# Four expert sums in place of three in a mixture-of-experts block: the third closed at expert 15, the fourth at expert 27

### What is the reference?

```python
buf = jnp.zeros((E, CAP + 1, Hq), x.dtype).at[sorted_e, dest].set(x[tok])[:, :CAP]
g = jnp.einsum('ech,ehf->ecf', buf, w_gate)
u = jnp.einsum('ech,ehf->ecf', buf, w_up)
y = jnp.einsum('ecf,efh->ech', jax.nn.silu(g) * u, w_down)
out = jnp.zeros((T, Hq), x.dtype).at[tok].add(gath * wv[:, None])   # T = 16 * 128 tokens, 256 wide
sh = jax.nn.silu(x @ sw_gate) * (x @ sw_up) @ sw_down
out = out + jax.nn.sigmoid(x @ w_shared_gate) * sh
```

### What was edited?

A fourth table is allocated and zeroed. Experts 0 to 14 use tables 0, 1, 2 in turn, 15 to 26 tables 0, 1, 3, and 27 to 31 tables 0 and 1. Table 2 is loaded a pair per expert behind experts 16 to 23 and added behind experts 18 to 25. Table 3 uses the same slots; it is loaded, all eight pairs in a row, when the addition of expert 26 has landed. VectorE adds its first three pairs behind experts 29, 30 and 31, and the other five between the units of the shared expert that follow.

```diff
-CLOSE = 21
-FIRST_ADD = 24
+CLOSE = {2: 15, 3: 27}
+FIRST_LOAD, FIRST_ADD = 16, 18
...
-                for first in (14, 18, 10)]
+                for first in (14, 18, 10, 10)]
...
         def sum_of(e):
-            return e % 3 if e < CLOSE else (e - CLOSE) % 2
+            if e < CLOSE[2]:
+                return e % 3
+            return (0, 1, 3)[e % 3] if e < CLOSE[3] else (e - CLOSE[3]) % 2
+
+        def landed(a, i):
+            return fin_sem[min(a, 2)][i]
...
-                if e == FIRST_ADD - 2:
+                if e == FIRST_LOAD:
                     sp.wait_ge(add_sem[2], all_added(2))
-                if e >= FIRST_ADD - 2:
-                    load_pair(2, 2 * (e - FIRST_ADD + 2))
-                    load_pair(2, 2 * (e - FIRST_ADD + 2) + 1)
-            for i in range(4, 2 * G):
-                sp.wait_ge(s["e_yout"], FIRST_ADD + i - 3)
-                load_pair(2, i)
+                if e >= FIRST_LOAD:
+                    load_pair(2, e - FIRST_LOAD)
+            sp.wait_ge(add_sem[3], all_added(3))
+            for i in range(2 * G):
+                sp.wait_ge(s["sum2_used"], i + 1)
+                load_pair(3, i)
...
-            pool.wait_ge(s["acc_init"], 48)
+            pool.wait_ge(s["acc_init"], 64)
...
             def add_sum(a, i):
-                dve.wait_ge(fin_sem[a][i], 16)
+                dve.wait_ge(landed(a, i), 32 if a == 3 else 16)
                 return dve.tensor_tensor(x_pair(i), x_pair(i), sums[a][:, 2 * i:2 * i + 2], ALU.add)
...
-                if e >= FIRST_ADD:
+                if FIRST_ADD <= e < FIRST_ADD + 2 * G:
                     add_next(2, e - FIRST_ADD)
+                if e >= E - 3:
+                    add_next(3, e - (E - 3))
...
-            for k in UNITS_END[:3]:
+            for i, k in enumerate(UNITS_END[:3]):
                 use(k)
+                for j in ((3, 4), (5, 6), (7,))[i]:
+                    add_next(3, j)
             add_next(1, 0)
```

More of the change, by code:

```diff
@@ L56, in flamingo_block @@
     buf = nc.dram_tensor("dispatched", [E * CAP, ROW], F32).ap()
-    accs = [nc.dram_tensor(f"expert_sum{i}", [ACCR, L], F32).ap() for i in range(3)]
+    accs = [nc.dram_tensor(f"expert_sum{i}", [ACCR, L], F32).ap() for i in range(4)]
     with ExitStack() as stack:
@@ L223, in flamingo_block @@
             gate_done up_done silu_done act_ready down_done down_used dve pool
-            e_tr e_xT e_gu e_silu e_act e_atr e_aT e_y e_yout fin_add""".split()
+            e_tr e_xT e_gu e_silu e_act e_atr e_aT e_y e_yout sum2_used fin_add""".split()
         s = {n: sem(n) for n in names}
@@ L231, in flamingo_block @@
         xe_sem = [sem(f"xe_in{i}") for i in range(NX)]
-        add_sem = [sem(f"added{i}") for i in range(3)]
+        add_sem = [sem(f"added{i}") for i in range(4)]
         fin_sem = [[sem(f"sum{a}_in{i}") for i in range(2 * G)] for a in range(3)]
         def sum_of(e):
-            return e % 3 if e < CLOSE else (e - CLOSE) % 2
+            if e < CLOSE[2]:
[3 more added lines that the diff above has]
+            return fin_sem[min(a, 2)][i]
         def slot_of(e):
@@ L334, in load_pair @@
                 sp.dma_start(sums[a][:, 2 * i:2 * i + 2],
-                             accs[a][2 * i * S:(2 * i + 2) * S, :].rearrange("(b p) l -> p b l", p=P)).then_inc(fin_sem[a][i], 16)
+                             accs[a][2 * i * S:(2 * i + 2) * S, :].rearrange("(b p) l -> p b l", p=P)).then_inc(landed(a, i), 16)
             for e in range(E - NX):
@@ L1011, in add_sum @@
             def add_sum(a, i):
-                dve.wait_ge(fin_sem[a][i], 16)
+                dve.wait_ge(landed(a, i), 32 if a == 3 else 16)
                 return dve.tensor_tensor(x_pair(i), x_pair(i), sums[a][:, 2 * i:2 * i + 2], ALU.add)
             def add_next(a, i):
-                if (before[a], i) in pair_mark:
+                if a == 3:
+                    dve.wait_ge(s["sum2_used"], i + 1)
+                elif (before[a], i) in pair_mark:
                     after(pair_mark[before[a], i])
-                pair_mark[a, i] = mark(add_sum(a, i))
-            before = {2: None, 1: 2, 0: 1}
+                ins = add_sum(a, i)
+                if a == 2:
+                    ins.then_inc(s["sum2_used"], 1)
+                    pair_mark[a, i] = None
+                else:
+                    pair_mark[a, i] = mark(ins)
+            before = {2: None, 3: 2, 1: 3, 0: 1}
             e_act(0)
```

### What did one profiled run look like?

How to read it: one execution, slowest core, us unless ns; L and a number is a source line. 1 busy time by engine, 2 the same in 40 slices (tenths; PEclk the granted TensorE clock), 3 DMA queues, 4 the chain that set the end, 5 groups by cost and what they waited for, 6 DMA issues and landing times.

```text
span 302.4 us, 5025 instructions
## 1 busy us (share of the span) xinstructions
PE 268.5 (89%) x1492; PEld 226.3 (75%) x1492; DVE 206.4 (68%) x588; ACT 123.2 (41%) x344; POOL 192.3 (64%) x265
## 2 busy tenths in 40 slices
PE   2978758999988989998698998899999999999990
PEld 2967648988887778897587787777777777777880
DVE  4599999889979989879835521144444444676585
ACT  2446735784769001567037610343333333321100
POOL 2897994848889876884677677026666666466100
PEclk9999995999999999999799999999999999999997
DMA  4996999999971120111199982529999998975897
GB/s 150 299 324 184 306 252 280 355 342 320 318 231 67 41 79 36 49 62 44 31 276 286 257 222 57 156 72 209 215 229 215 219 229 152 249 155 56 237 353 275
DMA packets 53402, 59.65 MB, mean 197 GB/s; under 512 B 6824, under 2 KB 49000, under 8 KB 53376
## 3 DMA queue, kind: packets, MB, share of 16 engines
q1 hardware_dynamic: 42368, 47.24, 53.7%
q0 software_dynamic: 7680, 8.95, 15.5%
q10 hardware_dynamic: 3328, 3.15, 3.1%
HBM read 36.83 MB, written 27.21 MB: 212 GB/s over the span
## 4 chain that ended last, share of the span: by engine, by line
PE 50%; DVE 28%; DMA 9%; issue 7%; ACT 3%; SPq 1%; ACTq 1%; DVEq 0%; POOL 0%; POOLq 0%
PE Y L1283 10%; DVE arena L812 7%; DMA expert_sum<-shared,ide 6%; PE pg L1106 5%; PE pu L1106 5%; PE Y L1301 3%; PE pd L1301 3%; DVE arena L797 3%; DVE x_sb L1013 2%; PE pm L1188 2%; DVE arena L804 2%; DVE arena L802 2%; PE Y L1094 2%; PE Y L1274 2%; PE Y L1145 2%
## 5 line engine op out<-in xcount | busy, mean ns | idle before, releaser
L408 POOL DMA_INDIRECT dispatched<-rows,dsu x64 | 63.4, 990 | 25.7 <-issue 24.2
L484 POOL DMA_INDIRECT expert_sum<-shared,ide x32 | 50.0, 1561 | 41.5 <-DVE shared L1003 32.8
L812 DVE TENSOR_REDUCE arena<-arena 128x128 f32<-128x1024 f32 x32 | 38.6, 1210 | 0.2
L1094 PE MATMUL Y<-arena 128*128 128x144 f32 x128 | 27.7, 299 | 12.1 <-DVE arena L804 11.9
L990 DVE TENSOR_TENSOR arena<-arena,Y 128x176 f32<-128x176 f32 x32 | 10.8, 338 | 35.1 <-ACT arena L710 35.1
L1094 PEld LDWEIGHTS Y<-arena 128*128 128x128 f32 x128 | 20.9, 195 | 15.5 <-issue 13.6
L703 ACT ACTIVATE arena<-Y,wn 128x128 f32<-128x128 f32 x64 | 20.0, 364 | 29.6 <-PE Y L1274 29.5
L565 ACT ACTIVATE silu<-pg 128x512 f32<-128x512 f32 x20 | 11.9, 594 | 47.4 <-PE pg L1106 47.2
L1096 PE MATMUL Y<-arena 128*128 128x144 f32 x128 | 26.7, 291 | 0.0
L1095 PE MATMUL Y<-arena 128*128 128x144 f32 x128 | 26.7, 291 | 0.0
L822 DVE TENSOR_TENSOR act<-silu,pu 128x512 f32<-128x512 f32 x20 | 13.6, 682 | 17.7 <-PE pu L1106 15.5
(11 more groups left out here) (191 smaller groups left out, 672.8 us busy)
## 6 DMA issues: line engine op xcount, KB each, us to landing
expert_sum<-zrow SPq DMA_DIRECT2D x3, 2176.0 KB, 14.5
arena<-expert_sum SPq DMA_DIRECT2D x24, 256.0 KB, 5.1
dispatched<-zrow SPq DMA_DIRECT2D x1, 4624.0 KB, 22.6
rows<-dispatched SPq DMA_DIRECT2D x32, 144.5 KB, 3.4
arena<-in_L_ffn_w_gate_dram SPq DMA_DIRECT2D x18, 176.0 KB
arena<-in_L_ffn_w_up_dram SPq DMA_DIRECT2D x18, 176.0 KB
arena<-in_L_ffn_w_down_dram SPq DMA_DIRECT2D x18, 176.0 KB
first_slots<-in_L_ffn_w_gate_dram SPq DMA_DIRECT2D x14, 176.0 KB
```

What stands on the lines that cost most here:

```text
L408: pool.indirect_dma_start(buf, bass.IndirectOffsetOnAxis(ap=dsu[:, t % 2, j:j + 1], axis=0), rows[:, t % 2, j // K, :], None, bounds_check ...
L484: pool.indirect_dma_start(accs[a], bass.IndirectOffsetOnAxis(ap=ide[:, e % NO:e % NO + 1], axis=0), ye(e), None, compute_op=ALU.add, bound ...
L812: dve.tensor_reduce(oT[:, g % 2, :, 2 * HD * p:2 * HD * (p + 1)].rearrange("l e (a j) -> l a e j", a=2), Z[:, p % 2].rearrange("l (a e) j ...
L1094: pe.matmul(yv[:, 0], TT[:, h, P:L], kvv[:, 0], start=True, stop=True)
```

### How fast was the old version?

| what | value |
|---|---|
| time, median of 3 (lowest to highest) | 302.75 us (301.35 to 303.9) |
| the profiled execution: its time, its span | 304.15 us, 302.4 us |
| TensorE, VectorE, ScalarE, GpSimd busy | 268.5, 206.4, 123.2, 192.3 us |
| DMA busy share in 215 to 240 us, in 262 to 277 us, in 277 to 289.4 us | 0.98, 0.70, 0.85 |
| additions to a table (32), first and last issued | 201.57 us, 279.45 us |
| loads of a pair (24), issue to landing, least / median / most | 2.8, 4.8, 7.2 us |

### What was expected?

Table additions, the last two tables' loads and VectorE's last adds bound the end. The lag of about 3 us goes, but VectorE's wait lands expert 30's addition 0.2 us later; with TensorE's last products +0.4 us: 303.2 us, likely 301.0 to 306.0.

### Faster or slower?

Slower: a run takes 0.83% more time than it did.

The kernel after the change took 305.03 us (median of 4 runs, 304.61 to 306.93), the one before 302.49 us in 4 runs: a ratio of 1.0083, 95% interval 1.0052 to 1.0113. The change costs about 2.5 us.

What follows compares the result with a forecast made beforehand.

Steps and rivals of the forecast that it cites:

- the sum: Expert 30's rows scaled at about 276.5, its addition 4 to 5 us, landing near 281.3, 0.2 us later than before.
- a row of 5.98 us: Slowest addition to a table: expert 26's takes 3.72 to 5.98 us; with a median load of 5.1, about 306.5 us.
- Table 2's adds only move from one covered place to another: VectorE's adds of table 2 in the changed kernel: their move doesn't shorten what follows expert 30's addition.
- a little: TensorE's later last products: an unsized extra beside expert 30's 0.2 us later landing, for +0.4 us in all.
- the lag: Two-table turn from expert 21 on lags behind experts; expert 30's addition issued about 3 us after scaling, at most that removed.
- VectorE's wait behind expert 29: Table 3's first pair lands near 275, VectorE wants it at 272.93: stands about 2 us, delaying work behind it.

### Why was the prediction right in its verdict and low in its size?

It forecast no change above 1%, 303.2 us within 301 to 306; measured was 305.03 us, a ratio of 1.0083 (1.0052 to 1.0113). The forecast loss was 0.4 us, the measured one about 2.5.

**The main cause.** Table 3's eight loads, asked for in a row when expert 26's addition had landed, run beside the additions of experts 28 and 29, and these took 7.0 and 7.8 us in place of 4.0 and 4.2. Additions to one table wait for one another, so those of experts 30 and 31, the last of tables 1 and 0, were issued late, and the loads of these tables with them. The last pair to be added landed 2.6 us later than in the kernel before, counted from the first addition to a table, and the end of the execution came 2.72 us later by the same count. With eight such loads put alone into the kernel before, it took 1.0132 of its time (1.0076 to 1.0188), about 4 us more; with seven of the eight loads left out, and with them a part of the experts' sum, the changed kernel took 0.9968 of the time before (0.9935 to 1.0000).

**The step that failed.** The prediction priced an addition beside eight loads at 4 to 5 us, gave that price to expert 30's alone, and had it land at 281.3 us. A delay of the additions ahead of it stood at nothing. The long ones were those of experts 28 and 29, at 7.0 and 7.8 us, which had to land before the additions of experts 30 and 31 could be issued. Expert 30's took 3.7 us, but was issued 3.5 us after its rows were ready and landed at 281.27. That is 283.5 on the scale of the kernel before (2.22 us are added, since the changed kernel began its additions that much earlier in its profile), 2.2 us later than forecast, about what the sum lacked. The prediction held a row of 5.98 us in hand, for expert 26's addition and the upper end of the range, and the profile of the kernel before has additions of up to 6.8 us; none of these went into the price beside the burst.

**Further steps that failed.** "Table 2's adds only move from one covered place to another" was wrong. Behind experts 18 and 20 a pair was wanted 2.1 us before it had landed, and the experts were about 1 us late from then on. Two experts lie between asking for a pair and adding it; with the additions of pairs moved two experts later, and table 3's behind the experts, all waits for a pair inside the experts went, and the kernel took 1.0044 (1.0017 to 1.0071) in place of 1.0083. For TensorE's last products the prediction put "a little". In the profile of the changed kernel TensorE stood 1.07 us for expert 31's activations and its granted clock was 0.72 over the 6 us around that; VectorE's product of the third late unit came 3.5 us later, of which 1.8 were there when expert 31's products began and 1.7 came behind that. With the additions moved, that stop and that fall of the clock were gone.

**What held.** The three-table turn does take the lag away: the additions of experts 26 to 29 wait for VectorE alone. What the lag was worth, at most 3 us by the prediction, shows at best in a kernel without the waits and without seven of the eight loads: 0.9923 (0.9889 to 0.9956), 2.3 us by the times, but only 0.5 us from the first addition on in its one profile. By the times, then, the burst (about 3.7 us) and the waits (about 1.4 us, not clear of the noise) took that gain back and 2.5 us more.

**What was luck.** Table 3 closed at 268.6 us, 270.8 on the scale of before, as forecast, but by two misses: expert 26's rows were scaled 0.97 us later than taken, and its addition landed 4.1 us after that where the sum had 5.0. VectorE's wait behind expert 29 was forecast at 2 us and was 0.70, mostly since the experts came to it 1.05 us late.

**What had no part.** The fourth table's zeroing changed nothing that can be measured: 1.0020 (0.9992 to 1.0048).

**What stays open.** In the changed kernel itself the late loads and VectorE's lateness behind TensorE's stop met within 0.1 us at the end, so what each would cost there alone isn't separated; the stop was looked at in one profile only. That the late additions are enough without it is shown by the changed kernel with VectorE's additions moved, once with all eight loads and once with one of them: VectorE came to the third late unit at the same time in both, TensorE's clock was full, and they took 304.66 and 300.79 us. Why TensorE's clock fell behind a stop of 1.07 us and not behind one of 2.97 us stays open. Whether the same eight loads, spread out, would leave the gain standing wasn't tried.

### What carries over to other kernels?

When a serial chain of small transfers sets the end, look at what large loads will fly beside its last links, and price each link by the longest rows of the trace, not by the quiet ones; a delay of a link that isn't the last can be handed on to the last, as here. The table closed early bought nothing here, as its loads were then sent in one burst into that chain. And where an engine takes a load in program order ahead of work that others need, allow for the load's longest time to landing in that stretch (here up to 5.8 us, where two experts took about 5), not for its median elsewhere.

### What did the runs show of the hardware that was not expected?

An indirect addition of an expert's 128 rows to a table landed 3.7 to 4.2 us after its issue at the end of the kernel before, and 6.7 to 7.8 us beside eight loads of 256 KB that another engine's queue had issued, in three kernels. The ones issued right behind the burst were back at 3.6 to 4.3 us; one issued beside table 1's loads took 6.2 us in the changed kernel.

Around a stop of TensorE of 1.07 us the granted clock was 0.72 over 6 us in the changed kernel, and 0.50 from 275 to 277.5 us. Around a stop of 0.64 us at the same place, with seven loads left out, it stayed at 1.00. The length of the stop alone doesn't tell: behind one of 2.97 us, in the kernel with VectorE's additions moved, it stayed at 1.00 too, and behind one of 4.49 us, in the kernel before with the burst added, it was 0.55 over 6 us. Each is one profile.
